# An attention and feed-forward kernel on eight cores: half of the score masks are written into PSUM ahead of the matmuls

## The chip, the cores and the metric

The program runs on the eight cores of one Trainium2 chip. Each core owns 512 of the 4096 target rows and computes its share alone. The metric is device time in microseconds (us) of the slowest core, from the first instruction to the last. Five engines work side by side on a core: TensorE (PE: matmuls; PEld is its loading of weights), VectorE (DVE), ScalarE (ACT), GpSimd (POOL) and SyncE (SP, which issues the DMAs). Each takes its instructions strictly in the order in which they were written, and semaphores make one wait for another.

## The reference, cut to what matters

```python
hs = layer_norm(x, ln1_scale, ln1_bias)              # 4096 sources x 512
ht = layer_norm(h_target, ln1_scale, ln1_bias)       # 4096 targets x 512
q = (ht @ Wq + bq).reshape(T, 8, 64) / 8
k = (hs @ Wk + bk).reshape(S, 8, 64)
v = (hs @ Wv + bv).reshape(S, 8, 64)
logits = einsum('thd,shd->hts', q, k)
logits = where(adj[None] != 0, logits, -1e30)        # adj: 4096 x 4096, about 0.8% ones
probs = softmax(logits)
ctx = einsum('hts,shd->thd', probs, v).reshape(T, 512)
ht = layer_norm(ht + ctx @ Wo + bo, ln2_scale, ln2_bias)
out = layer_norm(x + ht + gelu(ht @ W1) @ W2)
```

## The kernel before

The 4096 sources are cut into eight periods `p` of 512. Within a period the heads are taken in four pairs `m`, and the sources in four tiles `j` of 128. One such (period, pair of heads, tile) is a unit: 16 units in a period, 128 in all, numbered `u`. The work of a unit is:

- **scores** (L2258, matmuls on L2268): six matmuls of PE write the scores of 128 sources x 512 targets for two heads into `s_ps`, two PSUM banks, of which there is one set for all units. So the scores of a unit must wait until the unit ahead of it has been read out.
- **exp**: ACT reads `s_ps` and writes the exponentials to one of four `prob` buffers (L1772, in one instruction of 1024 elements per partition; in the last period two of 512, L1776).
- **mask** (L1940, instruction on L1945): DVE multiplies `prob` by `edge`, the 0/1 tile of the adjacency, in place.
- **add_probs** (L1949, L1964): DVE adds `prob` to `sums`, from which the softmax denominators come at the end.
- **products** (L2274, L2279): PE multiplies `prob` by V into `acc_ps`, eight matmuls for two units.

PE takes the units in pairs, an even one and the odd one behind it: scores(u), then projections of K and V for later periods (L2216, the filling work), scores(u+1), then the products of the two units of the pair before. In periods 1 to 6 each such pair holds one half of a projection of two tiles, 24 matmuls; the first half falls in the pairs that begin at units 0, 4, 8 and 12 of a period, the second half in those at 2, 6, 10 and 14. Period 0 holds larger or no filling (none in the pair of units 6 and 7). In the last period there is filling in its first pair only, and behind the even units 6, 10 and 14 stand `denominators` (L2293), behind 8 and 12 `spread_inverse` (L2302).

ACT and DVE have other work between: ACT rounds x for the projections (`x_hi`, L1633), makes `edge` from the adjacency (`adj_sizes` L1723 and `edges` L1730) and takes the finished K and V out of PSUM (L1693, L1699). DVE does the low parts of the same (L1901, L1922), the moments of x, and in units 0, 4, 8 and 12 of period 0 `first_shift`: the row maxima of the scores (L1931), which PE turns (L2286) before ACT can take the exponentials.

The order of each engine is written out by hand in its own loop over the units. The semaphores around the change are `scores_ok` (two per unit, PE), `exp_ok` (two per unit, ACT), `prob_ok` (one per masked unit, DVE), `edge_ok` and `added`.

Of the kernel before, what the change touches and what calls it, by code (L numbers as in the profile page):

```python
# [20 lines left out]
ACT = mybir.ActivationFunctionType  # L21
# [1228 lines left out]
def fast(nc, io, scr, mem):  # L1250
# [71 lines left out]
    ht_in, xt_in = ([sem(f"{n}{q}") for q in range(QT)] for n in ("ht_in", "xt_in"))  # L1322
    z_in = [sem(f"z_in{i}") for i in range(HEAD_X)]
    w_in = [[sem(f"w{n}{half}_in") for half in range(2)] for n in WEIGHTS]
    raw_in = [sem(f"raw_in{i}") for i in range(4)]
# [19 lines left out]
    edge_ok, scores_ok, exp_ok, prob_ok, pv_ok, added = (sem(n) for n in ("edge_ok", "scores_ok", "exp_ok", "prob_ok", "pv_ok", "added"))  # L1345
    top_row_ok, top_ok, top_turned, top_all, shift_ok = (sem(n) for n in ("top_row_ok", "top_ok", "top_turned", "top_all", "shift_ok"))
# [80 lines left out]
    def sync(sp):  # L1427
# [44 lines left out]
        sp.dma_start(ht[:, 0], ht_rows[0]).then_inc(ht_in[0], 16)  # L1472
        for i, name in enumerate(("ln1_scale", "ln1_bias")):
            sp.dma_start(mem["rows"][0:1, i], io[name].unsqueeze(0)).then_inc(ln1_in, 16)
        for q in range(1, QT):
            sp.dma_start(ht[:, q], ht_rows[q]).then_inc(ht_in[q], 16)
# [61 lines left out]
        def load_w12(i):  # L1538
            half = mem[f"w12_raw{i // 2}"]
            sp.dma_start(half[:, 4 * (i % 2):4 * (i % 2) + 4], w12_rows[i]).then_inc(raw_in[i], 16)  # L1540
# [76 lines left out]
    def scalar(act):  # L1617
# [143 lines left out]
        for u, (p, m, j) in enumerate(units):  # L1761
# [8 lines left out]
            if u in fill or u - 1 in fill or p < LAST:  # L1770
                act.wait_ge(scores_ok, 2 * u + 2)
                act.activation(prob[:, u % PR], s_ps[:], ACT.Exp, bias=top[:, 3, m:m + 1], scale=scale).then_inc(exp_ok, 2)  # L1772
            else:
                for h in range(2):
                    act.wait_ge(scores_ok, 2 * u + h + 1)
                    act.activation(prob[:, u % PR, h], s_ps[:, h], ACT.Exp, bias=top[:, 3, m:m + 1], scale=scale).then_inc(exp_ok, 1)  # L1776
            for c in rank_due(u):
                rank_rows(c)
# [15 lines left out]
        def split(f):  # L1794
            act.wait_ge(raw_in[f // 4], 16)
            if f < WR:
                act.wait_ge(pv_ok, UNITS * NC)
            else:
                act.wait_ge(down_ok, down_count(f - WR))
            act.copy(w12[:, f % WR, 0], raw(f)).then_inc(f_hi_ok, 1)  # L1800
# [23 lines left out]
    def vector(dve):  # L1824
        def moments(n, q):

            i = QT * n + q + 1
            dve.wait_ge(*(ht_in[q], 16) if n == 0 else (h1_ok if n == 1 else y_ok, q + 1))
# [119 lines left out]
        def add_probs(u):  # L1948
# [4 lines left out]
            dve.wait_ge(prob_ok, u + 1)  # L1953
            if p == 0 and j == 1:
# [5 lines left out]
                first = prob[:, (u - 1) % PR]  # L1960
            else:
# [72 lines left out]
        for u, (p, m, j) in enumerate(units):  # L2034
# [5 lines left out]
            mask(u)  # L2040
            if u != len(units) - 2:
                if u == len(units) - 1:
                    add_probs(u - 1)
                add_probs(u)
# [98 lines left out]
    def tensor(pe):  # L2143
# [113 lines left out]
        def scores(u):  # L2257
# [5 lines left out]
            if u > 0:  # L2263
                pe.wait_ge(exp_ok, 2 * u)
            for i, (b, q) in enumerate(((0, q_hi), (1, q_hi), (0, q_lo))):
                for h in range(2):
                    rows = slice(h * HD, (h + 1) * HD)
                    last = pe.matmul(s_ps[:, h], kst[rows, m, b, j * P:(j + 1) * P], q[rows, m], start=(i == 0), stop=(i == 2))  # L2268
# [3 lines left out]
        def products(u):  # L2272

            p, m, j = units[u]  # L2274
            pe.wait_ge(prob_ok, u + 1)
# [232 lines left out]
```

## Time and profile before

| what | value |
|---|---|
| timed runs, median of 3 | 607.79 us (606.96 to 609.17) |
| profiled execution, span of the slowest core (core 7) | 607.4 us |
| spans of the eight cores | 603.0 to 607.4 us |
| PE busy | 563.0 us (93%) |
| DVE busy | 471.6 us (78%) |
| ACT busy | 307.9 us (51%) |
| mean granted clock of TensorE | 0.973 of full speed |

The profiled execution is known by its span; the median of the timed runs lies 0.4 us above it. Period 0 of the attention runs from about 45 to 122 us, periods 1 to 6 to about 425 us, the last period to about 482 us; what follows is the output projection and the feed-forward part. Busy shares are means over these stages, which have different limits, so a stage is read from its own rows.

### The profile page before, as it was taken

How to read it: one execution, taken by the hardware profiler on the slowest of the kernel's cores; microseconds unless marked ns; L12 is line 12 of the kernel's file. 1: busy time of each engine (PE TensorE's matmuls, PEld its weight loads, DVE VectorE, ACT ScalarE, POOL GpSimd, SP SyncE). 2: the span in 40 equal slices, each digit the busy share in tenths (PEclk: the TensorE clock that was granted, in tenths of full speed). 3: DMA queues.
4: the chain of work that ended last, by engine and by line, in shares of the span. 5: the costliest groups of instructions: out<-in, count | busy, mean ns of one | idle time of the engine just before them, and what ended most of it. 6: DMA issues, size and time to landing. Idle time of an engine off the chain costs nothing.

```text
span 607.4 us, 9348 instructions; the slowest of 8 cores (603.0 to 607.4 us)
## 1 busy us (share of the span) xinstructions
PE 563.0 (93%) x3559; PEld 373.8 (62%) x3559; DVE 471.6 (78%) x560; ACT 307.9 (51%) x393; POOL 76.2 (13%) x60
## 2 busy tenths in 40 slices
PE   3898899999999999999999999999889978999992
PEld 1666457666656656666666566665344657888871
DVE  5867787699999989989999998887878686344434
ACT  2575445656565655656655665555456523333420
POOL 2320000000001001000100100000110124344411
PEclk9999999999999999999999999999878898999997
DMA  7852254323313313131331111210620136000002
GB/s 235 251 141 70 20 153 57 107 56 68 90 35 90 41 55 116 3 89 53 71 88 34 39 4 36 61 44 2 195 83 0 21 113 214 1 0 1 1 1 73
DMA packets 35789, 42.67 MB, mean 70 GB/s; under 512 B 17347, under 2 KB 17347, under 8 KB 35738
## 3 DMA queue, kind: packets, MB, share of 16 engines
q1 hardware_dynamic: 35738, 42.01, 25.8%
q8 instruction: 30, 0.49, 0.3%
q14 instruction: 21, 0.17, 0.1%
HBM read 40.72 MB, written 1.11 MB: 69 GB/s over the span
## 4 chain that ended last, share of the span: by engine, by line
PE 84%; DVE 7%; ACT 4%; issue 3%; DMA 0%; ACTq 0%; POOLq 0%; SPq 0%; POOL 0%; DVEq 0%
PE f_w_ps L2216 26%; PE f_acc_ps L2279 17%; PE f_s_ps L2268 16%; PE f_acc_ps L2384 8%; PE f_acc_ps L2394 3%; PE f_w_ps L2198 3%; PE f_s_ps L2394 3%; ACT f_prob L1772 2%; PE f_w_ps L2189 1%; DVE f_prob L1945 1%; PE f_w_ps L2293 1%; PE f_acc_ps L2321 1%; PE f_acc_ps L2237 1%; DVE f_stats L1831 1%; ACT f_prob L1776 1%
## 5 line engine op out<-in xcount | busy, mean ns | idle before, releaser
L1772 ACT ACTIVATE f_prob<-f_s_ps,f_top,f_x_scale 128x1024 f32<-128x1024 f32 x114 | 137.6, 1207 | 121.4 <-PE f_s_ps L2268 100.7
L1945 DVE TENSOR_TENSOR f_prob<-f_prob,f_edge 128x1024 f32<-128x1024 f32 x128 | 157.6, 1231 | 42.0 <-ACT f_prob L1772 34.7
L2216 PE MATMUL f_w_ps<-f_wkv,f_zt 64*128 64x512 f32 x768 | 180.6, 389 | 0.0
L2216 PE MATMUL f_w_ps<-f_zt,f_wkv 64*128 64x512 f32 x720 | 174.8, 389 | 0.0
L1964 DVE TENSOR_TENSOR f_sums<-f_sums,f_prob 128x1024 f32<-128x1024 f32 x120 | 149.0, 1242 | 4.2
L2216 PEld LDWEIGHTS f_w_ps<-f_zt,f_wkv 64*128 64x128 f32 x720 | 132.3, 184 | 16.9 <-DVE f_kst L1922 0.3
L2216 PEld LDWEIGHTS f_w_ps<-f_wkv,f_zt 64*128 64x128 f32 x768 | 136.7, 184 | 8.7
L2268 PE MATMUL f_s_ps<-f_q,f_kst 64*128 64x512 f32 x768 | 119.7, 413 | 11.5 <-ACT f_prob L1772 6.9
L2279 PE MATMUL f_acc_ps<-f_prob,f_v 128*64 128x512 f32 x512 | 130.1, 631 | 0.0
L2268 PEld LDWEIGHTS f_s_ps<-f_q,f_kst 64*128 64x128 f32 x768 | 69.6, 186 | 74.0 <-ACT f_prob L1772 27.6
L2279 PEld LDWEIGHTS f_acc_ps<-f_prob,f_v 128*64 128x64 f32 x512 | 32.3, 141 | 62.3 <-issue 56.4
L2106 DVE TENSOR_TENSOR f_hg<-f_prob,f_hg 128x512 fp32r<-128x512 f32 x16 | 28.1, 1759 | 47.0 <-ACT f_hg L1820 47.0
L2384 PE MATMUL f_acc_ps<-f_hg,f_w 128*128 128x512 f32 (+1 forms) x216 | 48.3, 378 | 3.6 <-DVE f_hg L1918 3.6
L1579 POOL TENSOR_TENSOR f_x_rstd<-f_x_var,f_minus_half 128x4 f32<-128x4 f32 x8 | 13.8, 1724 | 295.2 <-DVE f_x_var L1872 295.2
L1602 POOL TENSOR_TENSOR f_w<-f_w_raw,f_w 128x1024 fp32r<-128x1024 f32 x16 | 38.3, 2399 | 82.1 <-ACT f_w L1800 82.1
L2384 PEld LDWEIGHTS f_acc_ps<-f_hg,f_w 128*128 128x128 f32 x216 | 39.1, 201 | 10.7 <-DVE f_hg L1918 4.2
L1800 ACT CAST f_w<-f_w_raw 128x1024 fp32r<-128x1024 f32 x16 | 16.7, 1049 | 42.8 <-PE f_s_ps L2394 41.6
L1693 ACT CAST f_kst<-f_w_ps 128x512 fp32r<-128x512 f32 x32 | 18.7, 584 | 34.7 <-PE f_w_ps L2189 34.7
L1776 ACT ACTIVATE f_prob<-f_s_ps,f_top,f_x_scale 128x512 f32<-128x512 f32 x28 | 20.3, 774 | 19.9 <-PE f_s_ps L2268 19.8
L1633 ACT ACTIVATE f_zt<-f_xt,f_cols 128x512 fp32r<-128x512 f32 x32 | 22.3, 715 | 8.8 <-PE f_w_ps L2189 8.8
L2394 PE MATMUL f_acc_ps<-f_w,f_hg 128*128 128x512 f32 x96 | 24.4, 391 | 0.5 <-DVE f_hg L2106 0.5
L1922 DVE TENSOR_TENSOR f_kst<-f_w_ps,f_kst 128x512 fp32r<-128x512 f32 x32 | 22.0, 686 | 3.4 <-ACT f_kst L1693 3.2
(133 smaller groups left out, 476.5 us busy)
## 6 DMA issues: line engine op xcount, KB each, us to landing
f_xt<-in_xt SPq DMA_DIRECT2D x32, 256.0 KB, 4.4
f_adj<-in_adj_t SPq DMA_DIRECT2D x16, 512.0 KB, 4.4
f_w_raw<-in_w SPq DMA_DIRECT2D x4, 2048.0 KB, 13.5
f_z<-in_x SPq DMA_DIRECT2D x28, 256.0 KB, 2.7
f_ht<-in_h_target SPq DMA_DIRECT2D x4, 256.0 KB, 4.1
f_sums<-in_Wq SPq DMA_DIRECT2D x2, 512.0 KB, 6.8
f_v<-in_x SPq DMA_DIRECT2D x1, 1024.0 KB, 10.3
f_sums<-in_Wk SPq DMA_DIRECT2D x2, 512.0 KB, 13.9
```

What stands on the lines that cost most here:

```text
L1602: pool.tensor_tensor(w12[:, f % WR, 1], raw(f), w12[:, f % WR, 0].bitcast(F32), ALU.subtract).then_inc(f_lo_ok, 1)
L1633: act.activation(zt[c % 2][0][:, k], xt[:, k], ACT.Copy, scale=scale_col[:, k:k + 1]).then_inc(x_hi_ok, 1)
L1772: act.activation(prob[:, u % PR], s_ps[:], ACT.Exp, bias=top[:, 3, m:m + 1], scale=scale).then_inc(exp_ok, 2)
L1776: act.activation(prob[:, u % PR, h], s_ps[:, h], ACT.Exp, bias=top[:, 3, m:m + 1], scale=scale).then_inc(exp_ok, 1)
L1945: dve.tensor_tensor(prob[:, u % PR], prob[:, u % PR], edge[:, p % 2, j].unsqueeze(1).broadcast_to([P, 2, T]), ALU.mult).then_inc(prob_ok, 1)
L1964: dve.tensor_tensor(sums[:, m], first, prob[:, u % PR], ALU.add).then_inc(added, 1)
L2106: dve.tensor_tensor(g_lo[:, f % GR], g32[:, f % 2], g_hi[:, f % GR].bitcast(F32), ALU.subtract).then_inc(g_lo_ok, 1)
L2216: last = pe.matmul(task_bank(task), x, y, start=((part, k, i) == (0, 0, 0)), stop=False)
L2268: last = pe.matmul(s_ps[:, h], kst[rows, m, b, j * P:(j + 1) * P], q[rows, m], start=(i == 0), stop=(i == 2))
L2279: last = pe.matmul(acc_ps[rows, m], v_sb[:, p % 2, j, m * P + h * HD:m * P + (h + 1) * HD], prob[:, u % PR, h], start=((p, j) == (0, 0)), ...
L2384: last = pe.matmul(up_bank(f)[:, targets], w12[:, f % WR, b, cols], h2t[a][:, k, targets], start=(k == 0 and i == 0), stop=(k == KT - 1 an ...
L2394: last = pe.matmul(attn_bank(q), g[:, f % GR, cols], w12[:, f % WR, b, D:], start=(f == 0 and i == 0), stop=(f == FT - 1 and i == 2))
```

## The change

In every odd unit ACT writes the mask into `s_ps` before the scores are computed: 0 where there is an edge and -1e30 where there is none (one ACTIVATE with the function Copy, 1024 elements per partition, from the bytes of `edge`, scale 1e30 and bias -1e30 as constants). The six matmuls of that unit then add to it, since the first one no longer starts a new sum. The exponential of a masked score is 0, so DVE doesn't multiply that unit's `prob` any more; products and sums of an odd unit wait for the exponential in place of the mask. Even units stay as they were. The new instruction stands in ACT's order right behind the exponential of the even unit, waits for that one's `exp_ok`, and is waited for by the odd unit's scores. Two semaphore arrays are merged to make room for the new semaphore (`ht_in` and `raw_in` become `ht_w12_in`; the loads are the same). The last two units' sums lose a special order.

```diff
+    seed_ok = nc.alloc_semaphore("f_seed_ok")
...
+    def seeded(u):
+
+        return u % 2 == 1
+
+    def wait_prob(eng, u):
+
+        if seeded(u):
+            eng.wait_ge(exp_ok, 2 * u + 2)
+        else:
+            eng.wait_ge(prob_ok, u // 2 + 1)
...
+        def seed(u):
+
+            p, m, j = units[u]
+            act.wait_ge(edge_ok, 2 * p + j // 2 + 1)
+            act.wait_ge(exp_ok, 2 * u)
+            act.activation(s_ps[:], edge[:, p % 2, j].unsqueeze(1).broadcast_to([P, 2, T]), ACT.Copy,
+                           bias=NEG, scale=-NEG).then_inc(seed_ok, 1)
+
...
             if c > 1:
-                act.wait_ge(prob_ok, UNITS * (c - 1))
+                act.wait_ge(prob_ok, UNITS // 2 * (c - 1))
+                act.wait_ge(seed_ok, UNITS // 2 * (c - 1))
...
+            if not seeded(u):
+                seed(u + 1)
             for c in rank_due(u):
                 rank_rows(c)
...
-            dve.wait_ge(prob_ok, u + 1)
+            wait_prob(dve, u)
...
-            mask(u)
-            if u != len(units) - 2:
-                if u == len(units) - 1:
-                    add_probs(u - 1)
-                add_probs(u)
+            if not seeded(u):
+                mask(u)
+            add_probs(u)
...
-            if u > 0:
+            if seeded(u):
+                pe.wait_ge(seed_ok, u // 2 + 1)
+            elif u > 0:
                 pe.wait_ge(exp_ok, 2 * u)
...
-                    last = pe.matmul(s_ps[:, h], kst[rows, m, b, j * P:(j + 1) * P], q[rows, m], start=(i == 0), stop=(i == 2))
+                    last = pe.matmul(s_ps[:, h], kst[rows, m, b, j * P:(j + 1) * P], q[rows, m],
+                                     start=(i == 0 and not seeded(u)), stop=(i == 2), skip_group_check=seeded(u))
...
-            pe.wait_ge(prob_ok, u + 1)
+            wait_prob(pe, u)
```

On ACT, in periods 1 to 6, two pairs of units in a row (here the pairs that begin at units 12 and 14) read before the change so; a row marked x2 is two exponentials, the odd unit's of one pair and the even unit's of the next:

```order
L1772 ACTIVATE f_prob<-f_s_ps,f_top,f_x_scale 128x1024 x2
L1730 ACTIVATE f_edge<-f_adj 128x1024
L1772 ACTIVATE f_prob<-f_s_ps,f_top,f_x_scale 128x1024 x2
L1693 CAST f_kst<-f_w_ps 128x512
L1699 ACTIVATE f_v<-f_w_ps,f_x_rstd 128x512
L1772 ACTIVATE f_prob<-f_s_ps,f_top,f_x_scale 128x1024 x2
```

The same stretch of ACT after the change, where L1721 is the write of the mask into the score banks:

```order
L1792 ACTIVATE f_prob<-f_s_ps,f_top,f_x_scale 128x1024 x2
L1721 ACTIVATE f_s_ps<-f_edge 128x1024
L1750 ACTIVATE f_edge<-f_adj 128x1024
L1792 ACTIVATE f_prob<-f_s_ps,f_top,f_x_scale 128x1024 x2
L1721 ACTIVATE f_s_ps<-f_edge 128x1024
L1704 CAST f_kst<-f_w_ps 128x512
L1710 ACTIVATE f_v<-f_w_ps,f_x_rstd 128x512
L1792 ACTIVATE f_prob<-f_s_ps,f_top,f_x_scale 128x1024 x2
```

Every even unit's exponential is now followed by the write, ahead of whatever else ACT has to do before the odd unit's exponential.

On DVE, in period 0, from the odd unit 5 to the row maxima of unit 8, it read before:

```order
L1945 TENSOR_TENSOR f_prob<-f_prob,f_edge 128x1024
L1964 TENSOR_TENSOR f_sums<-f_prob 128x1024
L1861 BN_STATS f_x_stats<-f_z 128x6
L1867 BN_AGGR f_x_mv<-f_x_stats 128x2
L1945 TENSOR_TENSOR f_prob<-f_prob,f_edge 128x1024
L1964 TENSOR_TENSOR f_sums<-f_sums,f_prob 128x1024
L1945 TENSOR_TENSOR f_prob<-f_prob,f_edge 128x1024
L1964 TENSOR_TENSOR f_sums<-f_sums,f_prob 128x1024
L1861 BN_STATS f_x_stats<-f_z 128x6
L1867 BN_AGGR f_x_mv<-f_x_stats 128x2
L1931 TENSOR_REDUCE f_top<-f_s_ps 128x1
```

and it reads now (L1967 is the mask, L1987 the sum, L1953 the row maxima):

```order
L1987 TENSOR_TENSOR f_sums<-f_prob 128x1024
L1883 BN_STATS f_x_stats<-f_z 128x6
L1889 BN_AGGR f_x_mv<-f_x_stats 128x2
L1967 TENSOR_TENSOR f_prob<-f_prob,f_edge 128x1024
L1987 TENSOR_TENSOR f_sums<-f_sums,f_prob 128x1024 x2
L1883 BN_STATS f_x_stats<-f_z 128x6
L1889 BN_AGGR f_x_mv<-f_x_stats 128x2
L1953 TENSOR_REDUCE f_top<-f_s_ps 128x1
```

The two multiplications of units 5 and 7 are gone ahead of the row maxima; nothing else moved.

In the last period ACT's order, from the even unit 2 on, was before:

```order
L1772 ACTIVATE f_prob<-f_s_ps,f_top,f_x_scale 128x1024
L1776 ACTIVATE f_prob<-f_s_ps,f_top,f_x_scale 128x512 x6
L1716 CAST f_zt<-f_xt 128x1024
L1776 ACTIVATE f_prob<-f_s_ps,f_top,f_x_scale 128x512 x4
L1701 COPY f_den<-f_w_ps 128x8
L1776 ACTIVATE f_prob<-f_s_ps,f_top,f_x_scale 128x512 x4
```

and is now:

```order
L1792 ACTIVATE f_prob<-f_s_ps,f_top,f_x_scale 128x1024
L1796 ACTIVATE f_prob<-f_s_ps,f_top,f_x_scale 128x512 x2
L1721 ACTIVATE f_s_ps<-f_edge 128x1024
L1796 ACTIVATE f_prob<-f_s_ps,f_top,f_x_scale 128x512 x4
L1721 ACTIVATE f_s_ps<-f_edge 128x1024
L1735 CAST f_zt<-f_xt 128x1024
L1796 ACTIVATE f_prob<-f_s_ps,f_top,f_x_scale 128x512 x4
L1721 ACTIVATE f_s_ps<-f_edge 128x1024
L1712 COPY f_den<-f_w_ps 128x8
```

Before, a row of six holds the halves of units 2, 3 and 4, and a row of four those of an odd unit and the next even one; the write now stands behind the halves of every even unit, and so between them and the odd unit's.

## Rows read from the trace of the kernel before

**Rows 1.** Page: busy us, share of the span and instruction count of each engine.

```profile
PE 563.0 (93%) x3559; PEld 373.8 (62%) x3559; DVE 471.6 (78%) x560; ACT 307.9 (51%) x393; POOL 76.2 (13%) x60
```

**Rows 2.** Busy time by stage: period 0, periods 1 to 6, last period.

```profile
core 7: us, PE busy (x) PEld busy (x) DVE busy (x) ACT busy (x) POOL busy (x), PEclk, DMA share, GB/s
45.00:122.00 77.00, 71.17 (x532) 47.14 (x530) 57.44 (x81) 39.74 (x53) 3.07 (x2) 1.00 0.37 81
122.00:430.00 308.00, 304.95 (x2159) 195.15 (x2157) 280.84 (x302) 180.31 (x210) 9.60 (x5) 1.00 0.22 53
430.00:482.00 52.00, 47.45 (x258) 22.13 (x254) 43.25 (x39) 27.92 (x41) 4.89 (x2) 0.84 0.26 81
```

**Rows 3.** Groups of instructions by form: count | busy us, mean ns | idle before, releasers.

```profile
L1945 DVE TENSOR_TENSOR f_prob<-f_prob,f_edge 128x1024 f32<-128x1024 f32 x128 | 157.6, 1231 | 42.0 <-ACT f_prob L1772 34.7 <-ACT f_prob L1776 6.4
L1772 ACT ACTIVATE f_prob<-f_s_ps,f_top,f_x_scale 128x1024 f32<-128x1024 f32 x114 | 137.6, 1207 | 121.4 <-PE f_s_ps L2268 100.7 <-DVE f_top L1938 20.7
L1730 ACT ACTIVATE f_edge<-f_adj 128x1024 uint8<-128x1024 f32 x16 | 16.7, 1046 | 0.1
```

**Rows 4.** Timeline, ACT: start us, duration us; the second waits for the first.

```profile
41.60 1.06 ACT L1723 ACTIVATE f_adj<-f_adj 128x1024 f32<-128x1024 int32 x1
42.69 1.06 ACT L1730 ACTIVATE f_edge<-f_adj 128x1024 uint8<-128x1024 f32 x1
```

**Rows 5.** Timeline, period 3: scores and exponentials of two pairs, first and second half.

```profile
208.22 0.96 PE L2268 MATMUL f_s_ps<-f_q,f_kst 64*128 64x512 f32 x6
...
209.32 1.21 ACT L1772 ACTIVATE f_prob<-f_s_ps,f_top,f_x_scale 128x1024 f32<-128x1024 f32 x1 [1.24 <-PE f_s_ps L2268]
...
211.53 0.64 PEld L2268 LDWEIGHTS f_s_ps<-f_q,f_kst 64*128 64x128 f32 x6
...
214.40 0.96 PE L2268 MATMUL f_s_ps<-f_q,f_kst 64*128 64x512 f32 x6
...
215.51 1.21 ACT L1772 ACTIVATE f_prob<-f_s_ps,f_top,f_x_scale 128x1024 f32<-128x1024 f32 x1 [1.55 <-PE f_s_ps L2268]
...
217.93 0.64 PEld L2268 LDWEIGHTS f_s_ps<-f_q,f_kst 64*128 64x128 f32 x6
```

**Rows 6.** Timeline, period 0: units 6 to 8, then units 12 to 14.

```profile
75.88 0.97 PE L2268 MATMUL f_s_ps<-f_q,f_kst 64*128 64x512 f32 x6 [1.41 <-ACT f_prob L1772]
...
83.73 0.32 PE L2286 MATMUL f_acc_ps<-f_ident,f_top 128*128 128x128 f32 x1 [1.37 <-DVE f_top L1934]
...
103.56 1.21 ACT L1772 ACTIVATE f_prob<-f_s_ps,f_top,f_x_scale 128x1024 f32<-128x1024 f32 x1 [5.25 <-DVE f_top L1938]
104.67 1.05 ACT L1723 ACTIVATE f_adj<-f_adj 128x1024 f32<-128x1024 int32 x1
...
107.89 1.21 ACT L1772 ACTIVATE f_prob<-f_s_ps,f_top,f_x_scale 128x1024 f32<-128x1024 f32 x1
...
109.15 0.96 PE L2268 MATMUL f_s_ps<-f_q,f_kst 64*128 64x512 f32 x6 [0.54 <-ACT f_prob L1772]
```

**Rows 7.** Timeline, last period: units 2 and 3, 6 and 7, products behind 9.

```profile
432.96 1.45 ACT L1776 ACTIVATE f_prob<-f_s_ps,f_top,f_x_scale 128x512 f32<-128x512 f32 x2 [1.15 <-PE f_s_ps L2268]
...
434.46 1.19 PE L2268 MATMUL f_s_ps<-f_q,f_kst 64*128 64x512 f32 x6 [1.62 <-ACT f_prob L1776]
...
435.58 3.34 PE L2279 MATMUL f_acc_ps<-f_prob,f_v 128*64 128x512 f32 x8
...
446.88 1.45 ACT L1776 ACTIVATE f_prob<-f_s_ps,f_top,f_x_scale 128x512 f32<-128x512 f32 x2 [2.59 <-PE f_s_ps L2268]
...
448.57 1.57 PE L2268 MATMUL f_s_ps<-f_q,f_kst 64*128 64x512 f32 x6
...
456.39 1.94 PE L2279 MATMUL f_acc_ps<-f_prob,f_v 128*64 128x512 f32 x8
```

**Rows 8.** Busy time, last period: the first and last stretch at low clock.

```profile
435.00:438.00 3.00, 3.00 (x10) 0.77 (x8) 2.97 (x4) 1.45 (x2) 0.00 (x0) 0.50 1.02 258
...
476.00:479.00 3.00, 3.00 (x8) 0.78 (x5) 1.91 (x2) 2.47 (x4) 0.00 (x0) 0.50 0.00 0
```

More of the change, by code:

```diff
@@ L1321, in fast @@
         "mask_in", "ln1_in", "cols_in", "late_in", "adj_in", "whole_x_in"))
-    ht_in, xt_in = ([sem(f"{n}{q}") for q in range(QT)] for n in ("ht_in", "xt_in"))
+    ht_w12_in, xt_in = ([sem(f"{n}{q}") for q in range(QT)] for n in ("ht_w12_in", "xt_in"))
     z_in = [sem(f"z_in{i}") for i in range(HEAD_X)]
     w_in = [[sem(f"w{n}{half}_in") for half in range(2)] for n in WEIGHTS]
-    raw_in = [sem(f"raw_in{i}") for i in range(4)]
     rank_dma = sem("rank_dma")
@@ L1471, in sync @@
         ht_rows = io["h_target"].rearrange("(q p) d -> q p d", p=P)
-        sp.dma_start(ht[:, 0], ht_rows[0]).then_inc(ht_in[0], 16)
+        sp.dma_start(ht[:, 0], ht_rows[0]).then_inc(ht_w12_in[0], 16)
         for i, name in enumerate(("ln1_scale", "ln1_bias")):
@@ L1475, in sync @@
         for q in range(1, QT):
-            sp.dma_start(ht[:, q], ht_rows[q]).then_inc(ht_in[q], 16)
+            sp.dma_start(ht[:, q], ht_rows[q]).then_inc(ht_w12_in[q], 16)
         sp.dma_start(mem["cols"][:], io["cols"]).then_inc(cols_in, 16)
@@ L1539, in load_w12 @@
             half = mem[f"w12_raw{i // 2}"]
-            sp.dma_start(half[:, 4 * (i % 2):4 * (i % 2) + 4], w12_rows[i]).then_inc(raw_in[i], 16)
+            sp.dma_start(half[:, 4 * (i % 2):4 * (i % 2) + 4], w12_rows[i]).then_inc(ht_w12_in[i], 16)
         load_w12(0)
@@ L1794, in split @@
         def split(f):
-            act.wait_ge(raw_in[f // 4], 16)
+            act.wait_ge(ht_w12_in[f // 4], 32)
             if f < WR:
@@ L1827, in moments @@
             i = QT * n + q + 1
-            dve.wait_ge(*(ht_in[q], 16) if n == 0 else (h1_ok if n == 1 else y_ok, q + 1))
+            dve.wait_ge(*(ht_w12_in[q], 16) if n == 0 else (h1_ok if n == 1 else y_ok, q + 1))
             if n > 0:
@@ L1960, in add_probs @@
                 first = prob[:, (u - 1) % PR]
+                wait_prob(dve, u - 1)
             else:
```

## The prediction

> **What bounds the kernel now.** I read the page's busy shares first: PE 93%, DVE 78%, ACT 51% [rows 1]. A share over the whole span tells little, so I took the busy time by stage next [rows 2]. The reader is to see that the three stages of the attention have different limits. In periods 1 to 6 PE is busy 304.95 of 308 us: there is nothing to win but 3.05 us, although DVE is busy 280.84 of the same 308. In period 0 PE stands idle 77 - 71.17 = 5.83 us, in the last period 52 - 47.45 = 4.55 us, and there the granted clock is also low, 0.84 on average. So the bound is PE, working in order, and the question in each stage is what PE waits for. The third view is the timeline around the scores. In the last period the scores of an odd unit wait 1.62 us for the even unit's exponential [rows 7]; in period 0 they do so where there is no filling, 1.41 us in unit 7 [rows 6]. In periods 1 to 6 the weights for the odd unit's scores are loaded right behind the filling, with no wait [rows 5]. The loop that the change touches is thus PE's scores, ACT's exponential, PE's next scores, all through one set of score banks.
>
> **What goes.** DVE loses 64 of 128 masks of 1.231 us [rows 3], 78.8 us of busy time. In periods 1 to 6, where 48 of them lie, this hides behind PE and is worth nothing. It is worth something only where DVE ends a wait of PE: in period 0, unit 8, PE waits 1.37 us for the row maxima [rows 6], and two masks (units 5 and 7), 2.46 us, are gone ahead of them.
>
> **What comes.** ACT gets 64 writes of 128x1024. No row shows ACT writing PSUM, so I bound the duration. The nearest row is `edges`, the same count of elements, with no scale or bias taken from memory: 1.046 us [rows 3]. The upper bound is the exponential over the same banks, 1.207 us. I take 1.05 and keep 1.21 for the range; a shorter write can't be excluded, and would lower the second term below to 0. The write waits for its own engine's exponential, which costs 0.03 us: `edges` started at 42.69, and what it waited for ended at 41.60 + 1.06 = 42.66 [rows 4]. From ACT's end to PE's next scores it is 0.05 us: 432.96 + 1.45 = 434.41 against 434.46 [rows 7]. So the odd unit's scores can start 0.03 + 1.05 + 0.05 = 1.13 us after the even unit's exponential has ended, where it was 0.05: 1.08 later, unless PE has other work so long. Behind the write queue on ACT the roundings, the edges, the taking of K and V and the odd unit's exponential.
>
> By the Trainium skill (ScalarE: Activation LUTs, What ACT_TABLE_LOAD costs) an ACTIVATE with constant scale and bias takes 186 ns and 0.833 ns an element, an estimate of 1.04 us here, with which the 1.046 of `edges` agrees. The same page (Step-by-step: what each stage is for) says that ScalarE writes PSUM faster than SBUF; no row here shows it, and by that rule the write would be shorter than 1.05, which is the first rival below.
>
> **Periods 1 to 6.** In a pair with the first half of a filling, the exponential ends at 209.32 + 1.21 = 210.53; the write then lets PE go on at 211.66. The weights were loaded at 211.53 [rows 5]: 0.13 late. In a pair with the second half it ends at 215.51 + 1.21 = 216.72, PE could go on at 217.85, and loads at 217.93: hidden, by only 0.08. There are 24 pairs of each kind, so 24 x 0.13 = 3.1 us. With 1.21 it is 24 x 0.29 and 24 x 0.08, 8.9 us. PE has no slack to win it back.
>
> **Period 0.** In units 6 and 7, which have no filling, the odd scores come 1.08 later, but PE's 1.37 us of waiting for DVE behind it takes that up, since DVE is 2.46 less 1.08 early: 0. In units 12 and 13 ACT is queued without a gap from the exponential at 103.56 to the one at 107.89, and PE then waits 0.54 for the latter [rows 6]. The write puts all of that back by 0.03 + 1.05, so unit 14's scores start 1.08 later. I take 1.1 for the period, 0 to 2.4 for the range (both places free, or both paid with a write of 1.21).
>
> **The last period.** No filling covers anything from unit 2 on. Behind units 2, 4, 8 and 12 PE's scores follow the exponential, or a spreading of inverses which ends with it: 4 x 1.08 = 4.3 us. Behind 6, 10 and 14 the denominators cover a little: the exponential ended at 446.88 + 1.45 = 448.33, so scores start at 449.46, where they started at 448.57 [rows 7]: 3 x 0.89 = 2.7 us. Together 7.0, with 1.21 8.1. DVE's earlier sums win nothing back, as PE waits for ACT there.
>
> **The clock.** In the last period five of the seven pairs have a stretch at half the full clock, 1.2 GHz; the first and the last stand in [rows 8]. Each fell after a stretch in which PE waited for the exponential or ran the one-column denominators, and rose after one in which it was busy. In one the eight products took 3.34 us, at full clock 1.94 [rows 7]: 1.40 lost. The pairs of units 8 and 12, which had none, now get a wait of the same kind as unit 2's. I count seven in place of five: 2 x 1.40 = 2.8 us. Below, -2.8 (the longer waits swallow two low stretches, as a low clock costs nothing while PE waits); above, all of PE's work there at the low level: scores took 1.57 in place of 0.96 [rows 7], so a pair loses 2 x 0.61 + 1.40 = 2.6, seven pairs 18.3, less the 7.0 that is lost already: 11.3.
>
> The Trainium skill (TensorE: Matmul & The Clock Gate, HAM oscillation) says that a matmul stretch shorter than the wait ahead of the next starts at the low clock every time. By it all seven pairs have a low stretch, 2.8 us; by the five of seven in the rows alone the term would be 0.
>
> **The sum.** 1.1 + 3.1 + 7.0 + 2.8 = 14.0 us on a span of 607.4, so 621.4; the median of the timed runs lies 0.4 above the span, so 621.8, 2.3% slower. Bounds: 0 + 0 + 7.0 - 2.8 = 4.2, or 612.0; 2.4 + 8.9 + 8.1 + 11.3 = 30.7, or 638.5.
>
> **Rivals.**
> 1. The write is hidden wherever there is filling, and the clock loses nothing: 607.8 + 1.1 + 7.0 = 615.9. For it: 0.13 us is small, and a write of 0.92 makes it nothing. Against: the clock falls in this stage in rows that I have seen. Chance 0.25.
> 2. The write is as long as the exponential, and every pair pays: 607.8 + 2.4 + 8.9 + 8.1 + 2.8 = 630.0. For it: the same banks and the 1.207 us; against: the exponential takes scale and bias from memory, and the write doesn't. Chance 0.16.
> 3. The other side: DVE's queue sets the pace. It is busy 280.84 of 308 us [rows 2], and if its lag, not PE's own order, ended PE's waits, the masks would give back all of PE's idle time in periods 0 to 6, 5.83 + 3.05 = 8.9. With the last period's 7.0 still paid that is 605.9, faster; with that too covered, 598.9. It decides once those waits of PE that DVE ends are longer than the 1.1 of period 0 and the 7.0 together; of these I found 1.37 in one place. Chance 0.06.
> 4. The two balance: within 1.8 us of 607.8. Chance 0.03.
>
> **How the numbers follow.** My forecast has 0.50. The range is 612.5 to 632.0: it holds the forecast, rivals 1 and 2, and leaves out the ends where all bounds fall on one side, and rivals 3 and 4. About 0.3%, 1.8 us, is what a measurement of this kernel can tell from no change. Faster by more: 0.06 (rival 3); within: 0.03 (rival 4); slower by more: 0.91 (forecast, rivals 1 and 2).
>
> **What would show it.** In the profile after: the write as a group of 64 with a mean near 1.05 us; DVE busy about 79 us less, PE's work the same; in periods 1 to 6 the weight loads of odd scores waiting for ACT in every second pair by about 0.1 us; in the last period each odd unit's scores waiting about 2.7 us for ACT, where it was 1.6, and seven low stretches. The prediction is wrong if the last period isn't at least 5 us longer, if the write takes under 0.9 us or over 1.3, or if periods 1 to 6 get shorter.

## The result and the profile after

The changed kernel takes 624.01 us (median of 4 runs, 622.87 to 624.61), the kernel before 608.31 us beside it. The ratio is 1.0244, with a 95% interval of 1.0222 to 1.0266: 14.8 us slower (the two medians differ by 15.7; differences between kernels go by the ratio here and below). The forecast was 621.8. The profiled execution took 623.45 us, its slowest core (core 2) has a span of 621.3. Executions in which the cores of a die ran at a far lower granted clock throughout are left out here and below; a time without an interval comes from the one or two that remained, and two kernels that had too few were run again under a second name (`_again`).

The page of the changed kernel: busy time of the engines, four groups (count | busy us, mean ns | idle before, releaser), and the chain that ended last.

```profile
PE 568.7 (92%) x3559; PEld 371.3 (60%) x3559; DVE 396.7 (64%) x496; ACT 371.7 (60%) x457; POOL 75.3 (12%) x60
...
PE 78%; ACT 11%; DVE 4%; issue 4%; DMA 0%; ACTq 0%; POOLq 0%; POOL 0%; SPq 0%; DVEq 0%
...
L2291 PE MATMUL f_s_ps<-f_q,f_kst 64*128 64x512 f32 x768 | 122.5, 422 | 22.0 <-ACT f_s_ps L1721 14.0
...
L1967 DVE TENSOR_TENSOR f_prob<-f_prob,f_edge 128x1024 f32<-128x1024 f32 x64 | 78.4, 1225 | 70.2 <-ACT f_prob L1792 55.1
...
L1721 ACT ACTIVATE f_s_ps<-f_edge 128x1024 f32<-128x1024 uint8 x64 | 65.8, 1028 | 6.2 <-ACT f_prob L1792 0.4
```

DVE is busy 74.9 us less than in [rows 1], with 64 masks in place of 128; ACT is busy 63.8 us more, 65.8 of it the write (L1721). So the change does what it says. The scores (L2291) wait 22.0 us in all, 14.0 of them for the write; before, their waits came to 11.5. On the chain that ended last ACT has 11%; it had 4% before.

The first two stages are those of [rows 2], by the busy times of each engine. Two cores are shown: core 7, which is the core of the rows of before, and core 2, the slowest now.

```profile
core 7: us, PE busy (x) PEld busy (x) DVE busy (x) ACT busy (x) POOL busy (x), PEclk, DMA share, GB/s
45.00:122.00 77.00, 70.57 (x520) 45.68 (x518) 47.12 (x71) 46.17 (x59) 2.02 (x2) 1.00 0.35 81
122.00:430.00 308.00, 303.99 (x2153) 192.65 (x2150) 224.46 (x252) 228.51 (x258) 9.61 (x5) 1.00 0.21 53
...
core 2: us, PE busy (x) PEld busy (x) DVE busy (x) ACT busy (x) POOL busy (x), PEclk, DMA share, GB/s
45.00:122.00 77.00, 70.56 (x496) 45.05 (x494) 46.64 (x71) 44.81 (x57) 2.02 (x2) 0.96 0.36 80
122.00:430.00 308.00, 303.96 (x2160) 190.27 (x2158) 223.17 (x252) 228.05 (x258) 9.61 (x5) 1.00 0.22 53
```

The last period no longer ends by 482 us, so a window of fixed times would compare different work. It is taken from the start of the exponential of its unit 0 to that of its last unit: core 7 before, core 7 after, core 2 after.

```profile
425.90:475.54 49.64, 45.09 (x244) 22.38 (x245) 42.30 (x38) 26.44 (x39) 4.89 (x2) 0.86 0.27 85
...
429.45:485.70 56.25, 44.69 (x244) 22.77 (x245) 32.13 (x30) 34.38 (x47) 5.00 (x2) 0.88 0.21 76
...
432.24:491.50 59.26, 47.63 (x244) 23.38 (x245) 32.20 (x30) 34.36 (x46) 5.00 (x2) 0.83 0.24 72
```

Three things are to be seen. In the last period PE stands idle 56.25 - 44.69 = 11.56 us on core 7 and 11.63 on core 2, where it was 4.55: 7.0 and 7.1 more. The two cores differ in PE's busy time, 44.69 and 47.63, and in the granted clock, 0.88 and 0.83. In periods 1 to 6 PE is busy 304 of 308 us, as before, and DVE's 56 us less bring nothing. And core 2 has a granted clock of 0.96 in period 0, a stage where core 7 has 1.00, as in [rows 2]. Those rows are of one core; cores 3, 4 and 6 had 0.98 there already before the change.

Where the time went is read from the start of the same exponential on the same core before and after. On core 7 unit 0 of period 1 starts at 119.39 before and 120.89 after, unit 0 of the last period at 425.90 and 429.45, the last unit at 475.54 and 485.70. On core 2 these are 119.17 and 123.77, 425.59 and 432.24, 475.23 and 491.50.

| stage | predicted | core 7 | core 2 |
|---|---|---|---|
| period 0 | 1.1 | 1.5 | 4.6 |
| periods 1 to 6 | 3.1 | 2.05 | 2.05 |
| last period, clock included | 7.0 + 2.8 | 6.6 | 9.6 |
| up to the last exponential | 14.0 | 10.2 | 16.3 |
| span | 14.0 | 10.2 (617.6) | 14.7 (621.3) |

Core 2 loses 6.1 us more than core 7 up to the last exponential, and all of this lies in the two stages where its clock is lower. Behind the last exponential it takes 1.5 us less than before.

### The profile page after: what moved, and what is told of

It is laid out like the page before. It is cut to its first block, busy times and chain, and to the rows that moved or that the text cites. A ratio compares the mean times of both kernels' runs of the same rounds, so it can differ in the third digit from the quotient of the medians.

```text
span 621.3 us, 9348 instructions; the slowest of 8 cores (616.0 to 621.3 us)
## 1 busy us (share of the span) xinstructions
PE 568.7 (92%) x3559; PEld 371.3 (60%) x3559; DVE 396.7 (64%) x496; ACT 371.7 (60%) x457; POOL 75.3 (12%) x60
## 4 chain that ended last, share of the span: by engine, by line
PE 78%; ACT 11%; DVE 4%; issue 4%; DMA 0%; ACTq 0%; POOLq 0%; POOL 0%; SPq 0%; DVEq 0%
PE f_w_ps L2237 24%; PE f_s_ps L2291 17%; PE f_acc_ps L2303 16%; PE f_acc_ps L2408 7%; ACT f_prob L1792 4%; PE f_acc_ps L2418 3%; PE f_w_ps L2219 3%; PE f_s_ps L2418 3%; ACT f_s_ps L1721 2%; ACT f_prob L1796 2%; PE f_w_ps L2210 1%; ACT f_v L1710 1%; PE f_acc_ps L2258 1%; PE f_acc_ps L2345 1%; DVE f_stats L1853 1%
## 5 line engine op out<-in xcount | busy, mean ns | idle before, releaser
L1792 ACT ACTIVATE f_prob<-f_s_ps,f_top,f_x_scale 128x1024 f32<-128x1024 f32 x114 | 137.2, 1204 | 95.0 <-PE f_s_ps L2291 74.9
L1987 DVE TENSOR_TENSOR f_sums<-f_sums,f_prob 128x1024 f32<-128x1024 f32 x120 | 148.6, 1239 | 52.8 <-ACT f_prob L1792 40.7
L2237 PEld LDWEIGHTS f_w_ps<-f_wkv,f_zt 64*128 64x128 f32 x768 | 138.1, 186 | 12.3
L2291 PE MATMUL f_s_ps<-f_q,f_kst 64*128 64x512 f32 x768 | 122.5, 422 | 22.0 <-ACT f_s_ps L1721 14.0
L2303 PE MATMUL f_acc_ps<-f_prob,f_v 128*64 128x512 f32 x512 | 131.8, 637 | 0.2 <-ACT f_v L1710 0.2
L1967 DVE TENSOR_TENSOR f_prob<-f_prob,f_edge 128x1024 f32<-128x1024 f32 x64 | 78.4, 1225 | 70.2 <-ACT f_prob L1792 55.1
L2291 PEld LDWEIGHTS f_s_ps<-f_q,f_kst 64*128 64x128 f32 x768 | 67.0, 189 | 91.7 <-issue 31.7
L1721 ACT ACTIVATE f_s_ps<-f_edge 128x1024 f32<-128x1024 uint8 x64 | 65.8, 1028 | 6.2 <-ACT f_prob L1792 0.4
L1704 ACT CAST f_kst<-f_w_ps 128x512 fp32r<-128x512 f32 x32 | 18.5, 578 | 13.2 <-PE f_w_ps L2210 13.2
## 6 DMA issues: line engine op xcount, KB each, us to landing
f_sums<-in_Wk SPq DMA_DIRECT2D x2, 512.0 KB, 14.7
```

The lines of the kernel that those rows point to most:

```text
L1721: act.activation(s_ps[:], edge[:, p % 2, j].unsqueeze(1).broadcast_to([P, 2, T]), ACT.Copy, bias=NEG, scale=-NEG).then_inc(seed_ok, 1)
L1967: dve.tensor_tensor(prob[:, u % PR], prob[:, u % PR], edge[:, p % 2, j].unsqueeze(1).broadcast_to([P, 2, T]), ALU.mult).then_inc(prob_ok, 1)
L1987: dve.tensor_tensor(sums[:, m], first, prob[:, u % PR], ALU.add).then_inc(added, 1)
L2237: last = pe.matmul(task_bank(task), x, y, start=((part, k, i) == (0, 0, 0)), stop=False)
L2303: last = pe.matmul(acc_ps[rows, m], v_sb[:, p % 2, j, m * P + h * HD:m * P + (h + 1) * HD], prob[:, u % PR, h], start=((p, j) == (0, 0)), ...
```

## The experiments

The kernels below are the changed one with a small edit. Some give the write only to a part of the odd units; there VectorE masks every unit that has no write. The line numbers of these kernels are a few higher (the write is L1728, in the last of them L1731). Times are ratios to the kernel before on the same chip.

**Which stage costs how much.** Three kernels have the write in one stage alone.

```diff
     def seeded(u):
-        return u % 2 == 1
+        return u % 2 == 1 and u >= UNITS * LAST             # last_only
+        return u % 2 == 1 and UNITS <= u < UNITS * LAST     # middle_only
+        return u % 2 == 1 and u < UNITS                     # first_only_again
```

The last period alone:

> Odd units of the last period alone get the write (8 of 64); all others are masked by DVE as before. Theory (TensorE waits for the write where no filling covers it): seven pairs pay 7.0 us in all, and up to 3 us more by low clock, so 7 to 10 us above the kernel before. Rival (the 64 writes load ScalarE's queue, and each pair pays a little, wherever it stands): 8 of 64 writes, an eighth of the 15.7 us, 2 us. Rival (VectorE's relief pays some back): the same as the theory, since TensorE waits for ScalarE there.

Measured: 620.37 us, ratio 1.0193 (1.0175 to 1.0212), or 11.7 us. That is more than expected. The cores tell why; spans and mean granted clocks:

```profile
core 0: 617.8 us, clock 0.963
core 1: 611.6 us, clock 0.976
core 2: 618.0 us, clock 0.963
core 3: 615.8 us, clock 0.969
```

One program, and 6.4 us between core 1 and core 2: the four cores stand in the order of their clocks. In the last period, unit 0 to last unit, core 2 had this:

```profile
424.99:486.09 61.10, 49.47 (x244) 23.89 (x245) 33.25 (x31) 34.37 (x46) 5.01 (x2) 0.80 0.22 69
```

A mean of 0.80 over 61.10 us, with nothing between the levels 1.2 and 2.4 GHz, is 61.10 x 0.20 x 2 = 24.4 us at the lower; 0.86 before is 13.9 us of 49.64. PE is idle 61.10 - 49.47 = 11.63 us, and between 11.55 and 11.64 on all eight cores; in the changed kernel it is 11.55 to 11.66. So the waits are the same on every core. (Before, PE was idle 4.50 to 4.64 us on six cores, and 6.03 and 6.51 on the two with the highest clock.) What differs is the busy time, here 4.4 us more than before on core 7, and it goes with the clock.

Periods 1 to 6 alone:

> Odd units of periods 1 to 6 alone get the write (48 of 64). Theory: the filling covers it, but for the queue of ScalarE in the pair of units 6 and 7; the trace of the changed kernel shows 2 us on core 7, so 1.5 to 3 us above the kernel before. The prediction as written had 3.1 us from a late weight load in every second pair. Rival (each write costs the same): 48 of 64, 12 us.

Measured: 611.26 us, ratio 1.0041 (1.0027 to 1.0055), or 2.5 us, as expected. This kernel has the merged semaphores of the change too, and on core 0 its period 1 starts at 119.16 us and its last period lasts 49.8, where it was 119.15 and 49.7 before. So the merging costs nothing in those stages.

Period 0 alone (a first run of the same kernel gave 614.14 us, without an interval):

> The same kernel as first_only, for more runs. Theory: 1.1 us of waits and one more low stretch of the clock, 3 to 5 us above the kernel before. The prediction as written: 1.1 us.

Measured: 613.6 us, ratio 1.0070 (1.0044 to 1.0096), or 4.3 us, four times the 1.1 of the prediction. Two cores of the same execution show what happens. The busy times in 76 to 83 us, first of core 1, then of core 0 (the granted clock is the third number from the end):

```profile
76.00:83.00 7.00, 5.68 (x40) 3.43 (x42) 5.71 (x7) 3.86 (x5) 0.00 (x0) 1.00 0.91 209
...
76.00:83.00 7.00, 5.53 (x16) 1.94 (x18) 4.46 (x6) 4.01 (x5) 0.00 (x0) 0.56 0.87 194
```

The timeline: core 0 in that stretch, then the first exponential of period 1, on core 0 and on core 1:

```profile
77.47 1.65 PE L2305 MATMUL f_s_ps<-f_q,f_kst 64*128 64x512 f32 x6 [2.52 <-ACT f_s_ps L1728]
79.05 3.68 PE L2317 MATMUL f_acc_ps<-f_prob,f_v 128*64 128x512 f32 x8
...
123.92 1.21 ACT L1800 ACTIVATE f_prob<-f_s_ps,f_top,f_x_scale 128x1024 f32<-128x1024 f32 x1 [1.68 <-PE f_s_ps L2305]
...
120.89 1.21 ACT L1800 ACTIVATE f_prob<-f_s_ps,f_top,f_x_scale 128x1024 f32<-128x1024 f32 x1 [1.67 <-PE f_s_ps L2305]
```

On the same cores before, this start was at 119.50 on core 1 and 119.15 on core 0, so core 1 is 1.4 us behind and core 0 4.8. The 3.0 us between their starts arise where core 0's PE, behind its wait of 2.52 us for the write of unit 7, runs at a granted clock of 0.56: scores in 1.65 us, and eight products in 3.68, which take 0.96 [rows 5] and 1.94 [rows 7] at full clock. Both keep their distance up to the last period, which starts 1.2 and 4.7 us later than before. In the profile of the changed kernel seven of the eight cores have such a stretch there; in that of before none has. (The stretch of cores 3, 4 and 6 before lies near 56 us and costs little: their period 1 starts at 119.49 to 119.68, that of the other five at 119.00 to 119.50.)

The three parts sum to 18.5 us, the whole change costs 14.8. These totals don't add, since each is that of the slowest of eight cores with its own low stretches. The stages do, where the clock is alike: period 0 costs 1.4 alone (core 1, clock 1.00) and 1.5 in the changed kernel (core 7), periods 1 to 6 cost 1.7 alone (mean of the eight cores) and 2.05, the last period 6.7 (core 7, clock 0.88) and 6.6. That is 9.8 against 10.2.

**The clock taken out.** Each result has the span and the mean granted clock of every core. Over all the executions of a kernel a straight line was laid through these pairs. It scatters by 0.5 to 1.0 us a core, so its value is an estimate good to about half a microsecond, and it takes a microsecond at the lower level for equally dear wherever it falls. The lines aren't parallel either: 0.38 us for each 0.001 of clock before, 0.60 after.

| kernel | pairs | slowest core, mean: us, clock | line at clock 0.973 | against before |
|---|---|---|---|---|
| before | 296 | 606.8, 0.974 | 606.0 | |
| after | 32 | 621.8, 0.964 | 616.4 | +10.4 |
| last_only | 32 | 618.3, 0.963 | 613.5 | +7.5 |
| middle_only | 40 | 609.0, 0.971 | 608.0 | +2.0 |
| first_only_again | 32 | 611.2, 0.970 | 608.9 | +2.9 |
| middle_no7 (below) | 72 | 608.1, 0.974 | 607.1 | +1.1 |
| where_covered (below) | 72 | 607.9, 0.972 | 607.0 | +1.0 |
| all_but_unit_7 (below) | 32 | 622.7, 0.963 | 616.7 | +10.7 |

Of the 15.0 us between the slowest cores of before and after some 10.4 remain at an equal clock, and 4.6 go with the clock. This split is an estimate: at a clock of 0.964 in place of 0.973 the lines are 12.3 apart, and 2.7 would go with the clock. The parts (7.5 + 2.0 + 2.9) sum to 2.0 more than the whole by these lines; the stages read above don't show such an excess.

**The pair of units 6 and 7.** In the timeline of the changed kernel the largest step that stays, 0.24 us in each of periods 1 to 5, stands at unit 7 (period 6 has none), not in the pairs that the prediction charged. Two kernels take that write out: from periods 1 to 6 of middle_only, and from period 0 of the changed kernel.

```diff
     def seeded(u):
+        return u % 2 == 1 and UNITS <= u < UNITS * LAST and u % UNITS != 7   # middle_no7
+        return u % 2 == 1 and u != 7                                         # all_but_unit_7
```

> As middle_only, but unit 7 of each period is masked by VectorE (42 writes). Theory (what periods 1 to 6 pay stands mostly in the pair of units 6 and 7, where ScalarE converts statistics too and its queue delays the taking of K by 0.24 us): 1.2 to 1.5 us less than middle_only, so 0.8 to 1.5 us above the kernel before. The prediction as written (0.13 us in every pair with a first half of a filling, unit 7 is in one with a second half): no less than middle_only.

Measured: 610.89 us, ratio 1.0026 (1.0014 to 1.0038), or 1.6 us, a little above what was expected, with an interval that overlaps that of middle_only. At an equal clock it is 1.1 against 2.0. The stage itself, from unit 0 of period 1 to unit 0 of the last period, says the same: 306.5 us before, 308.2 in middle_only, 307.5 in middle_no7 (means of the eight cores, which agree within 0.4). So 6 writes of 48 carry 0.7 of the 1.7 us, much more than their share, but not most of it, as was expected.

> As the changed kernel, but unit 7 of period 0 is masked by VectorE (63 writes). Theory (the write behind unit 6, with no filling, makes TensorE wait 2.5 us and brings the low stretch of the clock near 77 us): the stretch is gone on all cores, and the kernel is 1 to 2.5 us faster than the changed one. Rival (the low stretch near 77 us has another cause): equal to the changed kernel, with the stretch.

Measured: 624.8 us, ratio 1.0256 (1.0234 to 1.0278): no gain, against what was expected. Yet the low stretch at 76 to 83 us is gone on all eight cores. Core 7 of this kernel, one of the two slowest cores of its profiled execution:

```profile
70.00:84.00 14.00, 11.79 (x77) 6.03 (x75) 11.51 (x16) 7.80 (x9) 0.00 (x0) 1.00 0.56 146
...
429.22:490.00 60.78, 49.08 (x244) 24.13 (x245) 31.99 (x30) 34.46 (x46) 5.00 (x2) 0.80 0.22 70
```

The clock is 1.00 around unit 7, and 0.80 in the last period, where core 2 of the changed kernel had 0.83. Period 0 did gain: period 1 starts at 120.4 to 121.4 us on the eight cores, on seven of the changed kernel's at 122.7 to 123.9. The slowest cores lost it again in the last period, 60.8 and 61.2 us here against 59.3. Over all executions the slowest cores have a mean clock of 0.963, those of the changed kernel 0.964: as much time at the lower level, only in another place. Why it comes out so alike is not shown.

**Is VectorE's relief worth anything?** Two kernels: the odd units neither masked nor written (that leaves their masking out), and the write with all 128 masks.

```diff
+    def seeded(u): return False           # no_odd_mask
+    def masked(u): return u % 2 == 0
...
+    def seeded(u): return u % 2 == 1      # write_and_mask
+    def masked(u): return True
```

> Odd units are neither masked by VectorE nor seeded by ScalarE, so masked edges of half the units count in the output: the masking of odd units is left out. This is VectorE's relief alone. Theory: it is worth the waits that VectorE ends in period 0, 1 to 2 us below the kernel before. Rival (VectorE sets the pace): 8.9 us below.

Measured: ratio 0.9979 (0.9967 to 0.9992), or 1.3 us faster. This is what the change could have won if its write were free. It stands in period 0, as the prediction read it: period 1 starts at 117.4 us in place of 119.4 (means of the eight cores), and periods 1 to 6 last 306.3 in place of 306.5. The rival in which DVE sets the pace (8.9 us) falls.

> All 64 writes as in the changed kernel, and VectorE masks every unit as before as well (the second masking changes no value). Theory: VectorE's relief was worth about what it took out of the wait for the row maxima in period 0, 1.4 to 2.5 us, so 1 to 4 us above the changed kernel. Rival (the relief is worth nothing): equal to the changed kernel. Rival (VectorE sets the pace): 8 us or more above it.

Measured: 626.21 us in a single execution, so without an interval, 2.2 above the median of the changed kernel. It agrees with a small relief and can't say more.

**Is it the length of the write?** One kernel writes the mask for one head only (the other head's scores start their own sum), one writes it twice, both with all 128 masks.

```diff
-            act.activation(s_ps[:], edge[:, p % 2, j].unsqueeze(1).broadcast_to([P, 2, T]), ACT.Copy,
-                           bias=NEG, scale=-NEG).then_inc(seed_ok, 1)
+            act.activation(s_ps[:, 0], edge[:, p % 2, j], ACT.Copy,          # half_write_again
+                           bias=NEG, scale=-NEG).then_inc(seed_ok, 1)
...
+            for i in range(2):                                              # write_twice
+                if i > 0:
+                    act.wait_ge(seed_ok, 2 * seeds[u] + 1)
+                act.activation(s_ps[:], edge[:, p % 2, j].unsqueeze(1).broadcast_to([P, 2, T]), ACT.Copy,
+                               bias=NEG, scale=-NEG).then_inc(seed_ok, 1)
```

> The same kernel as half_write, for more runs. Theory: 6 to 8 us above the kernel before, about half of what the whole write costs. Rival (each write has a fixed price, whatever its length): 15 us or more.

Measured: 615.32 us, ratio 1.0083 (1.0057 to 1.0110), or 5.1 us; a little under what was expected.

> ScalarE writes the mask twice, one write behind the other (about 2.1 us); VectorE masks all units as before. Theory: the cover that the filling of periods 1 to 6 gives is used up by one write (0.08 us were left), so there each of 48 pairs pays nearly all of the second, 0.9 to 1.1, 43 to 53 us, and the last period and period 0 pay 8 to 14 more: 50 to 65 us above write_and_mask. Rival (there is still room behind the filling, as the changed kernel paid so little there): 10 to 20 us.

Measured: 692.45 and 688.86 us, without an interval: some 64 us above write_and_mask. The rival of a write that is mostly covered (10 to 20) falls. The groups of the write in the two kernels, the half first, and the scores of the second:

```profile
L1728 ACT ACTIVATE f_s_ps<-f_edge 128x512 f32<-128x512 uint8 x64 | 38.5, 602 | 6.2 <-ACT f_prob L1800 0.4
```

```profile
L1731 ACT ACTIVATE f_s_ps<-f_edge 128x1024 f32<-128x1024 uint8 x128 | 131.6, 1028 | 7.9
...
L2308 PE MATMUL f_s_ps<-f_q,f_kst 64*128 64x512 f32 x768 | 130.0, 444 | 69.7 <-ACT f_s_ps L1731 63.3
```

A write of 0.60 us costs 5.1, one of 1.03 about 15 (17 with all masks kept), two of 1.03 some 80. The second write costs 64 / 64 = 1.0 us an odd unit on average, its whole length; the first one costs 0.23. Periods 1 to 6 show it most clearly (means of the eight cores): 306.5 us before and also with half a write, 308.6 with one (write_and_mask), 354.5 with two. There the second write costs 45.9 / 48 = 0.96 us a unit, the first 0.04, the half nothing. So the price is the length of the write less a cover, and the first write has just used up the cover in periods 1 to 6. A fixed price for each write falls.

**A version with writes only where there is cover.**

```diff
+    def seeded(u):
+        return u % 2 == 1 and u not in (1, 7, 13) and u % UNITS != 7 and u < UNITS * LAST + 2
```

> The write only where the changed kernel's trace shows it free: units 3, 5, 9, 11 and 15 of period 0, all odd units of periods 1 to 6 but unit 7, and unit 1 of the last period. Theory: within 1.5 us of the kernel before, on either side (the wait for the row maxima in units 4 to 8 is shorter, 0.3 to 1.4; five periods still pay 0.1). Rival (each write costs the same): 11 us above.

Measured: ratio 1.0013 (1.0001 to 1.0024), 0.8 us slower with 48 of the 64 writes. No cost to speak of, and nothing won: what the writes relieve is not what bounds the kernel. No version tried beats the kernel before, except the one that leaves work out.

## Why the prediction was right, and where not

The sum came out near (14.0 on the span, 13.9 between the slowest cores, 621.3 - 607.4), and the sign and the dearest stage are right. That it is so near is in part luck. On core 2 period 0 cost 3.5 us more than was predicted, periods 1 to 6 1.05 less, and the work behind the last exponential, which the sum left out, came out 1.5 shorter. The last period, the largest term, was right in both its parts; period 0 missed a cost, and the term of periods 1 to 6 stood in good part on the wrong mechanism.

**The write: right.** 1.05 us was taken, 1.028 measured, and 1.03 in every kernel that writes both heads. The Trainium skill (ScalarE: Activation LUTs, What ACT_TABLE_LOAD costs) gives 1.04 by the estimate in the prediction, and the trace agrees within 0.02. That page's rule that ScalarE writes PSUM faster than SBUF (Step-by-step: what each stage is for), on which the first rival stood, is worth 0.018 us here at most, by 1.028 against the 1.046 of `edges` [rows 3]; the two also differ in function and types, so even that isn't shown to be PSUM's doing.

**The write's own wait: too small, 0.03 for 0.09.** The pairs of the last period on core 7 of the changed kernel, units 2 and 3, then the scores of unit 7:

```profile
436.51 1.45 ACT L1796 ACTIVATE f_prob<-f_s_ps,f_top,f_x_scale 128x512 f32<-128x512 f32 x2 [1.15 <-PE f_s_ps L2291]
438.05 1.03 ACT L1721 ACTIVATE f_s_ps<-f_edge 128x1024 f32<-128x1024 uint8 x1
...
439.13 1.65 PE L2291 MATMUL f_s_ps<-f_q,f_kst 64*128 64x512 f32 x6 [2.74 <-ACT f_s_ps L1721]
440.71 3.68 PE L2303 MATMUL f_acc_ps<-f_prob,f_v 128*64 128x512 f32 x8
...
447.31 1.03 ACT L1721 ACTIVATE f_s_ps<-f_edge 128x1024 f32<-128x1024 uint8 x1
...
448.39 1.50 PE L2291 MATMUL f_s_ps<-f_q,f_kst 64*128 64x512 f32 x6 [2.73 <-ACT f_s_ps L1721]
```

The exponentials end at 437.96, the write starts at 438.05 and ends at 439.08, PE starts at 439.13: 1.17 us from end to start. The prediction said 1.13, of which 0.05 were there before. The longer wait and the shorter write nearly cancel.

**The last period's 7.0: right.** PE's idle time in the stage grew by 7.0 us on core 7 and 7.1 on core 2. The wait of the scores is 2.74 in the first two of these pairs, predicted 2.7; [rows 7] had 1.62. In the other five it is 0.85 to 1.71, where the denominators and the inverses stand ahead of it. All waits of the last period on core 7, before and after (total us, times, longest):

```profile
PE f_s_ps L2268 <- ACT f_prob L1776: 3.8, 3, 1.6
...
PE f_s_ps L2291 <- ACT f_s_ps L1721: 11.2, 7, 2.7
```

That is 7.4 more, and the stage is 6.6 longer on core 7, which had no more time at the lower clock there than before (0.88 of 56.25 us is 13.5 us of it, 0.86 of 49.64 is 13.9).

**The clock's 2.8: right in size on core 2, but not a fixed count.** On core 2 PE's busy time in the last period grew from 45.1 to 47.6 us, 2.5 more, and the stage is 3.0 longer than on core 7. The step that failed here is "seven in place of five", which made every core pay. Core 7 paid nothing. Over the eight cores of this one execution the stage lasts from 53.3 us to 59.3, with the same idle time (11.55 to 11.66), and before the change it lasted from 46.7 to 49.7: [rows 7] and [rows 8] are one core's. In place of a count that all cores share, the time at the lower level varies from core to core, and the kernel waits for the core that has most; in last_only three cores had 4.2 to 4.4 us more of busy time. The Trainium skill (TensorE: Matmul & The Clock Gate, HAM oscillation) tells of a loop in which each stretch of matmuls is shorter than the wait for the next and starts at the low clock every time. The prediction took this for all seven pairs, but its condition isn't met here: on core 7 the waits for the write are 0.85 to 2.74 us and the matmuls behind them run on for 3.7 us or more.

**Period 0's 1.1: mis-sized, 1.5 to 4.6.** Both of its steps did what was said. Units 6 to 8 on core 7:

```profile
76.24 1.03 ACT L1721 ACTIVATE f_s_ps<-f_edge 128x1024 f32<-128x1024 uint8 x1
...
77.32 0.98 PE L2291 MATMUL f_s_ps<-f_q,f_kst 64*128 64x512 f32 x6 [2.53 <-ACT f_s_ps L1721]
...
81.63 1.19 DVE L1953 TENSOR_REDUCE f_top<-f_s_ps 128x1 f32<-128x1024 f32 x1
...
83.72 0.32 PE L2310 MATMUL f_acc_ps<-f_ident,f_top 128*128 128x128 f32 x1
```

The scores of unit 7 wait 2.53 us, 1.12 more than in [rows 6]; the turn of the maxima starts at 83.72 without a wait, where [rows 6] have 83.73 behind 1.37 us of waiting for DVE. The delay was absorbed as predicted. Between the exponentials of units 12 and 13 the lag behind the kernel before grew from 0.25 to 1.40 us, by 1.15, predicted 1.08. What failed is the step "0" for units 6 and 7: it holds only at full clock. On the seven other cores of the profiled execution the granted clock fell around that longer wait, and core 0 of first_only_again shows the price, 3.0 us by the start of period 1. That the wait brings the stretch is shown by the profile of all_but_unit_7, where without this write no core has it. The prediction had looked for the clock in the last period alone, because [rows 2] have 1.00 in period 0. That all_but_unit_7 won nothing shows that this price isn't simply added to the slowest core's time.

**Periods 1 to 6, 24 x 0.13 = 3.1: it was 2.05, in good part by another mechanism.** First a pair with the first half of a filling, on core 7, the place of [rows 5]:

```profile
211.31 1.21 ACT L1792 ACTIVATE f_prob<-f_s_ps,f_top,f_x_scale 128x1024 f32<-128x1024 f32 x1 [1.24 <-PE f_s_ps L2291]
...
212.62 1.03 ACT L1721 ACTIVATE f_s_ps<-f_edge 128x1024 f32<-128x1024 uint8 x1
...
213.70 0.53 PEld L2291 LDWEIGHTS f_s_ps<-f_q,f_kst 64*128 64x128 f32 x6 [0.21 <-ACT f_s_ps L1721]
213.75 0.91 PE L2291 MATMUL f_s_ps<-f_q,f_kst 64*128 64x512 f32 x6
```

And the waits of weight loads for the write in 122 to 430 us (total us, times, longest):

```profile
PEld f_s_ps L2291 <- ACT f_s_ps L1721: 5.0, 24, 0.4
```

There are 24 late loads, as predicted, even later than predicted (0.21 each for 0.13). But no matmul of L2291 waits for the write in this stage: the load runs ahead of the array, which is still busy with what stands before. By the starts of the exponentials such a pair loses 0.02 to 0.07 us on core 7 as a rule, and part of it is given back later in the period. The largest loss stands here, units 6 and 7 of period 2, where ACT has a longer queue:

```profile
192.03 1.21 ACT L1792 ACTIVATE f_prob<-f_s_ps,f_top,f_x_scale 128x1024 f32<-128x1024 f32 x1 [1.56 <-PE f_s_ps L2291]
193.32 1.03 ACT L1721 ACTIVATE f_s_ps<-f_edge 128x1024 f32<-128x1024 uint8 x1
...
194.56 0.72 ACT L1644 ACTIVATE f_zt<-f_xt,f_cols 128x512 fp32r<-128x512 f32 x1
...
195.19 0.56 ACT L1704 CAST f_kst<-f_w_ps 128x512 fp32r<-128x512 f32 x1
...
195.65 0.68 ACT L1710 ACTIVATE f_v<-f_w_ps,f_x_rstd 128x512 f32<-128x512 f32 x1
...
196.24 1.20 ACT L1792 ACTIVATE f_prob<-f_s_ps,f_top,f_x_scale 128x1024 f32<-128x1024 f32 x1
...
197.58 0.96 PE L2291 MATMUL f_s_ps<-f_q,f_kst 64*128 64x512 f32 x6 [0.18 <-ACT f_prob L1792]
```

From 192.03 to 197.44 ACT stands still only for the 0.08 us ahead of the write: the write pushes the rounding (L1644), the taking of K and V (L1704, L1710) and unit 7's exponential back, and unit 8's scores wait 0.18 us for it; before, they had none. Five such pairs, those of periods 1 to 5, lose 5 x 0.24 = 1.2 of the 2.05 us. That is the cost which the prediction named in a sentence ("Behind the write queue on ACT") and didn't price. When middle_no7 leaves these writes out, the stage gets back 0.7 of 1.7 us; the rest is spread over the stage, and no run shows what it is.

**The rivals.** The first (615.9) had half of the truth, since the write is nearly hidden wherever there is filling, but the clock did lose. The second fell with the 1.028 us, the third with no_odd_mask, the fourth with the result.

## What to carry to other kernels

To move work off an engine that ends hardly a wait wins almost nothing (1.3 us for 64 masks of 1.2 us here), and to put it into a loop that two engines run in turn costs its whole length wherever nothing fills the gap; so ask first which waits end on the relieved engine. Where a write has cover, price the queue behind it on its own engine before the lateness of what it releases: a weight load 0.2 us late cost nothing, the exponential behind the write did. And where cores run the same program, a longer wait of TensorE can bring a stretch at the lower clock where there was none (here 2.53 us in place of 1.41, on seven cores of eight), so the slowest core's time must be taken with its granted clock beside it.

## What the runs showed of the hardware that was not expected

- A weight load that waits 0.21 us for its semaphore delayed no matmul in 24 of 24 pairs (no wait of L2291 for the write in 122 to 430 us on core 7).
- A wait on ACT for its own exponential costs 0.09 us, three times what it cost between two ACTIVATEs in [rows 4]. Without a wait the next one starts 0.10 us before the end of the exponential (103.56 + 1.21 against 104.67 in [rows 6]), so the dependence is worth 0.2 us.
- A half write (128x512) takes 0.602 us, not half of 1.028.
- Cores with the same program differ by 6.4 us in one execution of last_only, and follow their mean granted clock by 0.3 to 0.6 us for each 0.001.
